# Exponents of two groups ahead of the last four GELUs, with block-wise up weights and values moved by DMA

## What was changed

- The up weights are laid out block by block (silu and gate columns of one block side by side), loaded in three pieces of 1, 1 and 2 blocks, and rounded piece by piece on GpSimd alone; before, ScalarE rounded one half and GpSimd the other.
- For the first tile VectorE subtracts the mean while the root is being computed, and the scaling by the root is shared between VectorE and ScalarE.
- The GELUs of products 11 to 15 go to SBUF, and VectorE makes both the rounded high part and the low part from there. ScalarE does the exponents of groups 0 and 1 after GELU 11, with a table load before and after, and then GELUs 12 to 15.
- PSUM banks of the hidden products come from a list; the down products use banks 4 and 5; the first 8 score slots use banks 0 to 3.
- The values come by DMA: q is stored to DRAM and read back into an array for all subs, in pieces of 16 numbers (value and low part), with columns of ones at column 16. The picking products and their VectorE copies are gone. The order in which the keys' transpose writes its rows is changed to that which the split of the values needs.
- The last wait for the stores comes after the check of the flag that selects the general program.

```diff
+HIDDEN_BANKS = 4, 5, 0, 1, 2, 3, 4, 5, 0, 1, 4, 5, 4, 5, 6, 7
+EARLY = 8
+FIRST_COPIED = 11
+BURST = 2
+VALUE_COLS = 2 * HD + QUAD - HD
+ONES = 2 * HD
 STORES = (0, 2), (2, 4), (4, 6), (6, 7), (7, 8)
...
     def hidden_bank(n):
-        return bank[:, (4 + n) % 6]
+        return bank[:, HIDDEN_BANKS[n]]
     def score_slot(i):
-        first = 2 * ((i + 1) % SCORE_SLOTS)
+        first = 2 * (i % 2) if i < EARLY else 2 * ((i - EARLY + 2) % SCORE_SLOTS)
         return bank[:, first:first + 2]
...
+            def load_up(piece):
+                first, end = (UP + b * UP_BLOCK for b in UP_LOADS[piece])
+                sp.dma_start(raw[:, first:end], io["weights"][:, first:end]).then_inc(sem[f"up_loaded{piece}"], 16)
+            def keep_queries(u):
+                sp.wait_ge(sem["q_added"], u + 1)
+                sp.dma_start(io["kept"][u * TT:(u + 1) * TT].rearrange("(s p) e -> p s e", s=SUB), q_full[:, u]).then_inc(sem[f"q_kept{u}"], 16)
+            def spread_values(s):
+                u = s // SUB
+                if s % SUB == 0:
+                    sp.wait_ge(sem[f"q_kept{u}"], 16)
+                sp.dma_start(v_all[:, s, :, 0:2 * HD], io["kept"][s * P:(s + 1) * P].rearrange("(n t) (r x) -> (t r) n x", t=BLOCK_TOK, x=2 * HD)
+                             ).then_inc(sem[f"values_moved{s}"], 16)
...
-            load_raw(0)
+            for piece in range(len(UP_LOADS)):
+                load_up(piece)
             sp.wait_ge(sem["x_loaded0"], 16)
             load_raw(1)
...
-            for s in range(SUBS):
+            keep_queries(0)
+            keep_queries(1)
+            move_turned(0)
+            spread_values(0)
+            spread_values(1)
+            move_turned(1)
+            spread_values(2)
+            spread_values(3)
+            spread_values(4)
+            move_turned(2)
+            spread_values(5)
+            move_turned(3)
+            spread_values(6)
+            spread_values(7)
...
+            def round_up(piece):
+                first, end = (UP + b * UP_BLOCK for b in UP_LOADS[piece])
+                pool.wait_ge(sem[f"up_loaded{piece}"], 16)
+                nc.gpsimd.tensor_copy(w_hi[:, first:end], raw[:, first:end]).then_inc(sem["up_rounded"], 1)
...
+            def centre(u):
+                for s in range(SUB):
+                    nc.vector.tensor_scalar(xn_nat[:, u, s], x_nat[:, u, s], mem["moments"][:, u, s, 0:1], None, ALU.subtract).then_inc(sem["centred"], 1)
+            def scale_half(u):
+                dve.wait_ge(sem["rstd_ready"], u + 1)
+                for s in range(0, SUB, 2):
+                    dve.wait_ge(sem["centred"], s + 1)
+                    nc.vector.tensor_scalar(xn_nat[:, u, s], xn_nat[:, u, s], mem["rstd"][:, u, s:s + 1], None, ALU.mult).then_inc(sem["normed"], 1)
...
-                if n == 2 * UNITS - 1:
+                if n < FIRST_COPIED:
+                    whole = hidden_bank(n)
+                    dve.wait_ge(sem["high_done"], n + 1)
+                else:
+                    whole = hf[:, k]
                     dve.wait_ge(sem["gelu_done"], n + 1)
-                    nc.vector.tensor_copy(high, hidden_bank(n)).then_inc(sem["last_high_done"], 1)
-                    dve.wait_ge(sem["last_high_done"], 1)
-                else:
-                    dve.wait_ge(sem["high_done"], n + 1)
-                nc.vector.tensor_tensor(low, hidden_bank(n), high.bitcast(F32), ALU.subtract).then_inc(sem["low_done"], 1)
...
-                nc.vector.transpose(turned[:, s % 2, 0].rearrange("p (h j t) -> p j h t", h=HALVES, j=NJ),
-                                    src.rearrange("p j c d -> p j (c d)").unsqueeze(2).broadcast_to([P, NJ, 2, 2 * HD])).then_inc(sem["turned"], 1)
+                nc.vector.transpose(turned[:, s % 2, 0].rearrange("p (h c t r) -> p r c h t", h=HALVES, c=CHUNKS, t=BLOCK_TOK),
+                                    src.rearrange("p (r c) a d -> p r c (a d)", c=CHUNKS).unsqueeze(3).broadcast_to([P, NJ // CHUNKS, CHUNKS, 2, 2 * HD])
+                                    ).then_inc(sem["turned"], 1)
...
                 if n == 8:
+                    largest_norms()
                     judge_weights(3)
                 if n == 9:
-                    largest_norms()
+                    peak_score()
                 if n == 10:
+                    shift()
+                if n == FIRST_COPIED + 1:
                     judge_weights(2)
                     worst_low_bits()
-                if n == 11:
-                    peak_score()
-                if n == 13:
-                    shift()
-                    values_out(0)
-                if n == 14:
+                    turn(2)
                     raise_flag()
-                    values_out(1)
+                    turn(3)
                 hidden_low(n)
-            turn(2)
             add_feed_forward(0)
-            turn(3)
             add_feed_forward(1)
             for s in range(SUBS - 2):
                 turn_outputs(s)
-                if s == SUBS - 3:
-                    features_out(s)
-                values_out(s + 2)
-                if s < SUBS - 3:
-                    features_out(s)
+                features_out(s)
...
+            def scale_other_half(u):
+                act.wait_ge(sem["rstd_ready"], u + 1)
+                for s in range(1, SUB, 2):
+                    act.wait_ge(sem["centred"], s + 1)
+                    nc.scalar.activation(xn_nat[:, u, s], xn_nat[:, u, s], ACT.Copy, scale=mem["rstd"][:, u, s:s + 1]).then_inc(sem["normed_act"], 1)
...
-                nc.scalar.activation(hidden_bank(n), hidden_bank(n), ACT.Gelu, scale=scales[:, (2 + layer) * KB + b:(2 + layer) * KB + b + 1]
+                if n < FIRST_COPIED:
+                    to = hidden_bank(n)
+                else:
+                    act.wait_ge(sem["gated_low_done"], UNITS - 2)
+                    to = hf[:, k]
+                nc.scalar.activation(to, hidden_bank(n), ACT.Gelu, scale=scales[:, (2 + layer) * KB + b:(2 + layer) * KB + b + 1]
...
+            gelu(FIRST_COPIED)
             act.wait_ge(sem["tables_loaded"], 2)
             load_table(ACT.Exp)
-            for n in range(GROUPS):
+            for n in range(BURST):
+                for half in range(2):
+                    exponents(n, half)
+            act.wait_ge(sem["tables_loaded"], 3)
+            load_table(ACT.Gelu)
+            for n in range(FIRST_COPIED + 1, 2 * UNITS):
+                gelu(n)
+            act.wait_ge(sem["tables_loaded"], 4)
+            load_table(ACT.Exp)
+            for n in range(BURST, GROUPS):
...
-                    pe.wait_ge(sem["silu_rounded"], 1)
-                    pe.wait_ge(sem["gate_rounded"], 1)
+                if k < len(UP_LOADS):
+                    pe.wait_ge(sem["up_rounded"], k + 1)
...
+                elif n < 10:
+                    pe.wait_ge(sem["low_done"], n - 5)
+                elif n < 12:
+                    pe.wait_ge(sem["low_done"], n - 3)
+                elif n == 12:
+                    pe.wait_ge(sem["low_done"], 11)
+                elif n == 13:
+                    pe.wait_ge(sem["gelu_done"], 12)
+                elif n == 14:
+                    pe.wait_ge(sem["shift_ready"], 1)
                 else:
-                    pe.wait_ge(sem["low_done"], n - 5)
+                    pe.wait_ge(sem["flag_ready"], 1)
...
+                pe.wait_ge(sem["w_rounded"], 2 * KB + 1)
+                pe.wait_ge(sem["gelu_done"], UNITS + KB + u + 1)
                 for i in range(KB):
                     pe.wait_ge(sem["low_done"], UNITS + u * KB + i + 1)
                     for part, h in enumerate((up_hi, up_lo)):
-                        last = nc.tensor.matmul(sub_bank(u), w_hi[:, W3 + i * P:W3 + (i + 1) * P], h[:, u, i], start=(i == 0 and part == 0),
+                        last = nc.tensor.matmul(down_bank(u), w_hi[:, W3 + i * P:W3 + (i + 1) * P], h[:, u, i], start=(i == 0 and part == 0),
...
-                    pe.wait_ge(sem["v_out"], s + 1)
+                    pe.wait_ge(sem[f"values_moved{s}"], 16)
+                    if s == 0:
+                        pe.wait_ge(sem["ones_set"], 1)
                     if s < 2:
-                        pe.wait_ge(sem["ff_added"], s + 1)
+                        pe.wait_ge(sem["gelu_done"], 2 * UNITS - 1 + s)
                     else:
                         pe.wait_ge(sem["attention_added"], s - 1)
...
-                        last = nc.tensor.matmul(out, v_aug[:, s % 2, h, c, g], probs[:, n % E_RING, g // 2, g % 2, c * POS:(c + 1) * POS],
+                        last = nc.tensor.matmul(out, v_all[:, s, HALVES * g + h, c * HD:c * HD + QUAD], probs[:, n % E_RING, g // 2, g % 2, c * POS:(c + 1) * POS],
...
-            for n in range(2 * UNITS - 1):
+            for n in range(FIRST_COPIED + 1):
                 hidden(n)
                 if n == 2:
                     q_product(0)
                 if n == 3:
                     q_product(1)
```

(120 more changed lines are left out.)

69 lines of the change are left out of this document (24 added, 45 removed).

## The program it belongs to

```python
def attention(x, wq, bq, wu, bu):          # 16 heads of 8 numbers, EMB = 128
    q = einsum('bse,oe->bso', x, wq) + bq
    qh = q.reshape(HEADS, b, s, hd)        # a plain reshape; keys and values are the same numbers
    attn = softmax(einsum('hbqd,hbkd->hbqk', qh, qh) / sqrt(emb))
    out = einsum('hbqk,hbkd->hbqd', attn, qh).reshape(b, s, emb)
    return einsum('bse,oe->bso', out, wu) + bu

def feed_forward(x, ...):                  # 128 -> 512 -> 512 -> 512 -> 128, weights of -1, 0, 1 with a scale per row
    h = silu(tlin(x, w1)) * tlin(x, w2)
    h = gelu(tlin(h, h1)); h = gelu(tlin(h, h2))
    return tlin(h, w3)

xn = layernorm(x)
y = x + attention(xn) + feed_forward(xn)
```

## Baseline

| | before |
|---|---|
| device time, median of 3 (us) | 98.94 (98.94 to 99.02) |
| span of the profiled execution (us) | 97.2 |
| TensorE products busy | 86.7 us, 89% |
| ScalarE busy | 69.2 us, 71% |
| VectorE busy | 63.6 us, 65% |
| GpSimd busy | 19.8 us, 20% |
| mean granted TensorE clock, core 5 | 0.986 |

### Its profile

One profiled execution on the slowest core, in us unless ns is written; L12 is line 12 of the kernel. 1 busy time (PEld: TensorE's weight loads), 2 busy tenths in 40 slices (PEclk: granted clock), 3 DMA queues, 4 the chain that ended last, 5 costly groups with the idle time before them and its releaser, 6 DMA issues.

```text
span 97.2 us, 1769 instructions; the slowest of 8 cores (95.6 to 97.2 us)
## 1 busy us (share of the span) xinstructions
PE 86.7 (89%) x662; PEld 59.8 (62%) x662; DVE 63.6 (65%) x141; ACT 69.2 (71%) x93; POOL 19.8 (20%) x30
## 2 busy tenths in 40 slices
PE   4997799999999999999999989799999999999510
PEld 3754486667888888877876765365646556555200
DVE  2373777799489799799344694239696686446720
ACT  6002379999996957756355999999999999995000
POOL 4042585970006997000000000000000000000000
PEclk9999999999999999999999999999999999999995
DMA  1789997000000040500000008200513416101020
GB/s 55 195 221 323 312 355 274 3 0 0 0 7 0 3 196 20 216 3 0 7 0 0 0 13 315 103 0 7 216 79 137 159 63 256 68 7 57 3 62 5
DMA packets 3692, 9.09 MB, mean 94 GB/s; under 512 B 352, under 2 KB 1248, under 8 KB 3424
## 3 DMA queue, kind: packets, MB, share of 16 engines
q1 hardware_dynamic: 3680, 8.94, 26.6%
HBM read 4.22 MB, written 0.52 MB: 49 GB/s over the span
## 4 chain that ended last, share of the span: by engine, by line
PE 68%; ACT 9%; DMA 7%; DVE 5%; issue 4%; SPq 1%; DVEq 0%
PE bank L629 30%; PE bank L708 15%; DMA raw<-in_weights 7%; PE bank L690 6%; PE bank L676 4%; PE bank L722 4%; ACT probs L528 3%; ACT probs L492 3%; PE bank L605 2%; PE bank L644 2%; PE bank L588 2%; DVE up_lo L277 2%; DVE hf L270 2%; PE bank L715 1%; ACT L466 1%
## 5 line engine op out<-in xcount | busy, mean ns | idle before, releaser
L528 ACT ACTIVATE probs<-bank,shift 128x1024 f32<-128x1024 f32 x32 | 32.8, 1119 | 0.3
L708 PE MATMUL bank<-probs,v_aug 128*32 128x256 f32 x256 | 16.7, 384 | 0.5
L510 ACT ACTIVATE bank<-bank,small 128x512 f32<-128x512 f32 x16 | 10.6, 660 | 8.8 <-PE bank L629 8.7
L629 PE MATMUL bank<-up_hi,w_hi 128*128 128x512 f32 x32 | 13.0, 406 | 0.1
L629 PE MATMUL bank<-mid_hi,w_hi 128*128 128x512 f32 x32 | 13.0, 406 | 0.0
L629 PE MATMUL bank<-mid_lo,w_hi 128*128 128x512 f32 x32 | 12.6, 395 | 0.0
L629 PE MATMUL bank<-up_lo,w_hi 128*128 128x512 f32 x32 | 12.6, 394 | 0.0
L708 PEld LDWEIGHTS bank<-probs,v_aug 128*32 128x32 f32 x256 | 7.3, 109 | 5.4 <-issue 1.4
L289 DVE TENSOR_TENSOR up_lo<-bank,up_hi 128x512 fp32r<-128x512 f32 x8 | 5.5, 689 | 4.8 <-ACT up_hi L519 4.7
L361 DVE STREAM_TRANSPOSE o_tok<-bank 128x512 f32<-128x512 f32 x8 | 5.7, 710 | 3.5 <-PE bank L708 3.5
L571 PE MATMUL bank<-mid_lo 128*128 128x512 f32 x18 | 6.6, 533 | 1.5 <-DVE mid_lo L231 1.5
(11 more groups left out here) (82 smaller groups left out, 138.3 us busy)
## 6 DMA issues: line engine op xcount, KB each, us to landing
raw<-in_weights SPq DMA_DIRECT2D x2, 1024.0 KB, 9.7
mid_hi<-rows SPq DMA_DIRECT2D x4, 512.0 KB, 3.2
xn_hi<-rows SPq DMA_DIRECT2D x2, 512.0 KB, 2.9
xn_lo<-rows SPq DMA_DIRECT2D x2, 512.0 KB, 2.9
rows<-in_x SPq DMA_DIRECT2D x2, 256.0 KB, 3.4
raw<-in_weights SPq DMA_DIRECT2D x1, 512.0 KB, 7.0
y_sum<-in_xT SPq DMA_DIRECT2D x1, 512.0 KB, 9.5
out_T<-y_sum SPq DMA_DIRECT2D x3, 128.0 KB, 2.7
```

Of the source, the lines that this page charges most:

```text
L510: nc.scalar.activation(hidden_bank(n), hidden_bank(n), ACT.Gelu, scale=scales[:, (2 + layer) * KB + b:(2 + layer) * KB + b + 1]).then_inc( ...
L528: nc.scalar.activation(probs[:, n % E_RING, half].rearrange("p g m -> p (g m)"), score_slot(2 * n + half).rearrange("p g n -> p (g n)"), A ...
L629: last = nc.tensor.matmul(hidden_bank(n), w_hi[:, at + i * HID:at + i * HID + P], h[:, u, i], start=(i == 0 and part == 0), stop=(i == KB ...
L708: last = nc.tensor.matmul(out, v_aug[:, s % 2, h, c, g], probs[:, n % E_RING, g // 2, g % 2, c * POS:(c + 1) * POS], start=(c == 0), stop= ...
```

## Forecast, written ahead of the run

TensorE's gapless chain was taken to bound the hidden layers, ScalarE's gapless exponents the attention stage. 98.94 less 3.8 (1.1 entrance, 2.7 early exponents) plus 0.3 for slips gives 95.4 us, range 94.3 to 97.0.

## Measured

Change in run time: -1.3%.

The kernel takes 97.63 us (median of 4 runs, 96.96 to 97.81) against 98.94 us for the kernel before: a ratio of 0.9866 with a 95% interval of 0.9831 to 0.9901. Run again beside the experiments on another chip it took 97.97 us, 0.983 of the kernel before on that chip (0.9765 to 0.9895). The forecast was 95.4 us. The slowest core's span in the profiled execution is 95.0 us against 97.2; it fell by 2.2 us, the time by 1.3.

The account below looks back on a forecast made before the run.

Parts of the forecast that it names:

- The entrance: Start to up block 1: block-wise weights and centring ahead of the root bring block 1 and all that follows some 1.1 us earlier.
- The end of hidden product 11: Hidden layers on TensorE: product 11 ends at 42.9 us instead of near 43.96, by the 1.1 us gained before it.
- ScalarE's last row of exponents: Attention on ScalarE: after loads, four exponents and four GELUs, 28 exponents start at T+12.4 us; before, 32 at T+11.7.
- A wait of 0.7 us before exponent 7: ScalarE's last row: 0.7 us allowed for waiting on the second down product, down(1), before exponent 7.
- The exponents were to keep their pace: Attention: without picking products (0.62 us per 128 tokens) TensorE has room below 4.1 us per 128 tokens; exponents keep pace.
- Four exponents less the later start of the row and the wait: ScalarE's row: four exponents (4.1 us) less later start (0.7) and wait (0.7) gain 2.7 us.
- The copies of values in small pieces: Queue shared with turned heads: at 5 us per copy against a 4.1 us period, the kernel takes about 101 us.
- slips: Whole kernel: some slip in the new order costs perhaps 0.3 us, added to the forecast time.

## Review

### Why the forecast was right in its direction and 2.2 us too low

The change made the kernel 1.3 us faster (98.94 to 97.63 us, ratio 0.9866, 0.9831 to 0.9901), where 95.4 us was forecast. Three parts make this up.

- Most comes from doing four of the 32 exponents ahead of the last GELUs, with what moves along (GELUs 11 to 15 to SBUF, their rounded high parts on VectorE). Its size is an estimate from two runs: the kernel before without the picking products had a ratio of 0.9911 to the kernel before, and the kernel after with the old write order of the keys' transpose had 0.9729; they differ by nearly all the rest of the change, 1.8% or about 1.8 us (two of the eight pickings and a part of the time outside the span are in it too). Of that rest the new entrance alone gave nothing (0.9996), leaving the value DMA out made nothing faster (0.9921), and putting the last wait for the stores back changed the time by 0.2 us (98.15 against 97.97). With the four exponents put back behind all GELUs the kernel took 101.46 us against 97.97 beside it, 3.5 us more; about 2.0 us of this arise because TensorE, in that arrangement, runs short of work and its clock falls, which it didn't in the kernel before.
- The picking products left TensorE: 0.9% or 0.9 us, by the kernel before without them.
- The new write order of the keys' transpose took 1.1 us back: with the old order alone the kernel took 96.83 against 97.97 us.

The steps of the forecast, one by one:

- **The entrance was to give 1.1 us, at up block 1 and at all behind it.** This is the first step that failed. At the median core block 1 came 0.1 us earlier (11.5 to 11.4 us) and the first hidden product 0.1 us (18.5 to 18.4); put alone into the kernel before, the new entrance made 0.9996 (0.9956 to 1.0036). The step took the waits of the slowest core, whose up weights were rounded only at 9.18 us and whose first hidden product started at 19.17, for those of the kernel; other cores began the rounding as early as 7.3 us. And the chain behind did not follow: the first up product came 1.0 us earlier, but VectorE's normalising of the second tile, for which block 1 waits, began only 0.5 us earlier and took 1.46 us instead of 1.11 (medians). Between the two slowest cores the first hidden product did come 0.84 us earlier, which is luck of the core as much as gain. With only the entrance changed the last exponent came 0.2 us earlier than before, and a last store of 4.1 instead of 3.2 us used that up.
- **The end of hidden product 11 was to come at 42.9 us instead of 43.96.** It came at 43.85; at the median core the GELU behind it started 0.6 us later than before (43.3 to 44.0). The forecast gave the new write order of the keys' transpose no price at all, and this is the second step that failed. The transpose takes 1,156 instead of 701 ns, twice ahead of this point, and TensorE waited 0.35 us for the largest norms behind them; the spreading of the peak, which now also stands ahead of product 11, holds TensorE for another 0.3 us. From the first hidden product to that GELU the kernel after takes 25.6 us, with the old write order 25.1, the kernel before 24.9 (medians). The Trainium skill, in SBUF — State Buffer (Door 1: The DMA port swizzle), says that SBUF has lines of 16 bytes and that an access which crosses to a new line costs; for fp32 that is a step of four elements. The trace agrees with that: the old order writes neighbouring elements, the new one every eighth, 32 bytes apart. No other step was run.
- **ScalarE's last row of exponents was to begin 12.4 us after product 11.** It began 12.24 us after it (56.09 us), so loads, four exponents and four GELUs were sized well. A switch of table cost 1.28 us and 0.20 for the first small instruction. The Trainium skill, in ScalarE: Activation LUTs (What ACT_TABLE_LOAD costs), has 1,283 ns for the load and about 1,380 ns of drain, 2.66 us per switch. The trace agrees with the load, but shows no such drain: a load starts 0.02 us after the last GELU and the next exponent is under way 1.4 us later. By that page's figure, an estimate, two more switches would have cost 5.3 us, more than the four exponents; the measurement decides.
- **A wait of 0.7 us before exponent 7.** It is there, with 1.08 us.
- **The exponents were to keep their pace, taken as ScalarE's own.** They went faster: 28 took 28.4 us instead of the 28.9 that its sum has. The forecast read a row of exponents with only 0.3 us of idle time as ScalarE at its limit. But TensorE set that pace: every fourth exponent started 0.18 us late. With the picking products left out of the kernel before, the row shrank from 33.11 to 32.43 us and the time by 0.9%. This error worked for the change and hid part of what it lost.
- **A gap of 0.6 us before exponent 24** was not foreseen. The scores ahead of it wait for the seventh of the eight turned subs, which is issued at 72.3 us and lands 5.1 us later, where the transfers before and behind it take 2.9 and 3.2. It isn't the value copies: without them it stays. It isn't the transpose alone either: one core of the kernel before with only the entrance changed has such a landing (5.0 us) with the old order. With the old order in the kernel after this transfer takes 3.2 to 3.7 us, and the gap is gone on all eight cores. Why it is late was not found.
- **Four exponents less the later start of the row and the wait were to bring 2.7 us.** From the end of product 11 to the last exponent the kernel before takes 44.8 us and the kernel after 42.4, so 2.4 us were gained. The nearness is partly luck: the longer wait and the gap before exponent 24 (1.0 us together) are set against the quicker pace and the earlier start (0.7 us).
- **The copies of values in small pieces** were named as the way to a slower kernel, if each took 5 us. They land in 3.2 to 5.2 us, but all are issued by 56 us, and leaving them out gained nothing.
- **The span fell by 2.2 us and the time by 1.3.** The time less the longest span is 1.84 us in the kernel before (median of 25 runs) and 2.4 to 2.6 in the first four runs of the kernel after, 2.1 to 3.2 when it was run again. The forecast took them to fall alike. It isn't the place of the last wait for the stores (2.95 us with it put back), nor the value DMA (3.2 us without), and 0.3 us of it comes already when picking is left out of the kernel before (2.2 us). Its cause stays open.

The profiled execution of the kernel after took 97.54 us, 2.1 us more than forecast. Its slowest core ended product 11 0.95 us late and the row from there another 0.3; from the last exponent to the end of the span it took 0.4 us more than the slowest core before, with a last store of 3.9 instead of 3.4 us; 0.8 us more lay outside the span; and 0.3 us had been allowed for slips.

### What to carry to other kernels

Read a wait on several cores before it goes into a sum: the slowest core of one profile has the kernel's delays and its own. When a wait is removed, follow the chain behind it to its end: the first up product gained 1.0 us, the second block 0.1. When an engine's access pattern changes, price it anew even if the number of elements stays; here 0.45 us more for each transpose cost 1.1 us at the end. And when work is moved ahead on one engine, ask what it lets the other engines do in the meantime: without the early exponents, in that order of its work, TensorE ran short and its clock fell.

### What the runs showed of the hardware

- Without early exponents TensorE was busy 2.77 us of the 4 from 54 to 58 us; the granted clock was then 0.50 (the lower level, 1.2 GHz) over 58 to 62 us and 0.68 over the next four, with 16 products at 1.94 us where 1.07 is usual. In the kernel after, where TensorE waits for exponents as well (5.43 us busy in the 6 us from 60), the clock stays at 1.00. The Trainium skill, in TensorE: Matmul & The Clock Gate (What's actually happening), has two states, 1.2 and 2.4 GHz; a mean of 0.68 over a stretch agrees with a change between them within it.
- A vector transpose of 128x512 fp32 took 1,156 ns instead of 704 when only its write order was changed, so that its neighbouring results were written 32 bytes apart.
- ScalarE's exponents of 128x1024 start 1.00 us apart at their quickest, although each is recorded with about 1.1 us. The records overlap, so a late start of 0.18 us hides in them: a row of busy time almost without idle time didn't mean that the engine ran at its limit.
- A transfer of 512 KB within SBUF took 2.9 to 3.5 us throughout the kernel before, and 4.0 to 6.9 us on single issues in the kernel after and its variants, with and without small DMA pieces.
- The first up weights landed between 7.2 and 9.1 us on the eight cores of one execution of the kernel before.
